# Second layer: VectorE instead of GpSimd makes the three parts of a unit's row maxima

## What was changed

`split` moves from GpSimd's program to VectorE's. There its three operations are placed one by one behind the maxima 0, 1 and 2 of the third step (s == 2), with a new semaphore between them. For the first unit they stand behind the maxima 24, 26 and 28 of the opening stretch. `split` stood ahead of the third step's side work on GpSimd.

```diff
+        m_part = sem("mpart")
 ...
-            def split(u):
-
-                pool.wait_ge(m_copied, u + 1)
-                do(TT(mrest[:, :], mcopy[:, :], mparts[:, u % 2, 0, :], ALU.subtract))
-                do(g.tensor_copy(mparts[:, u % 2, 1, :], mrest[:, :]))
-                TT(mparts[:, u % 2, 2, :], mrest[:, :], mparts[:, u % 2, 1, :], ALU.subtract).then_inc(m_split, 1)
 ...
-            split(0)
 ...
-                    if s == 2 and u + 1 < U:
-                        split(u + 1)
 ...
+            def split(u, step):
+
+                if step == 0:
+                    wait(m_copied, u + 1)
+                    TT(mrest[:, :], mcopy[:, :], mparts[:, u % 2, 0, :], ALU.subtract).then_inc(m_part, 1)
+                elif step == 1:
+                    wait(m_part, 2 * u + 1)
+                    V.tensor_copy(mparts[:, u % 2, 1, :], mrest[:, :]).then_inc(m_part, 1)
+                else:
+                    wait(m_part, 2 * u + 2)
+                    TT(mparts[:, u % 2, 2, :], mrest[:, :], mparts[:, u % 2, 1, :], ALU.subtract).then_inc(m_split, 1)
 ...
                 reduce_max(n)
                 if n >= 8:
                     add(QB * K0 + n - 8)
+                if n >= 24 and n % 2 == 0 and n < 30:
+                    split(0, (n - 24) // 2)
 ...
                     for j in range(4):
                         if u + 2 < U:
                             reduce_max((u + 2) * 16 + s * 4 + j)
+                        if s == 2 and j < 3 and u + 1 < U:
+                            split(u + 1, j)
                         if s == 3 and j == 0 and u:
                             finish(u - 1)
                         next(work)
```

## The computation

```python
qh = q.reshape(b, s, N_QUERY, N_HEAD, D_HEAD)        # 4, 8, 8
kh = k.reshape(b, s, N_HEAD, D_HEAD)
vh = v.reshape(b, s, N_HEAD, D_HEAD)
scores = jnp.einsum('bsqhd,bthd->bqhst', qh, kh) * scale
probs = jax.nn.softmax(scores, axis=-1)
a_dot = jnp.einsum('bqhst,bthd->bsqhd', probs, vh)
...
out = a_dot * (1.0 - w) + a_mem * w
```

## Baseline

| | before |
|---|---|
| time, median of 3 | 2791.12 us (2788.31 to 2795.64) |
| profiled execution, its own time | 2789.84 us |
| its span | 2788.0 us |
| busy over the span | PE 72%, DVE 66%, ACT 46%, POOL 42% |
| second layer's score matmuls (64 units) | 1393.5 to 2490.8 us |

### Profiler output for the unedited kernel

How to read it: one execution, slowest core, us unless ns; L and a number is a source line. 1 busy time by engine, 2 the same in 40 slices (tenths; PEclk the granted TensorE clock), 3 DMA queues, 4 the chain that set the end, 5 groups by cost and what they waited for, 6 DMA issues and landing times. The chain is left out here.

```text
span 2788.0 us, 41511 instructions
## 1 busy us (share of the span) xinstructions
PE 2005.4 (72%) x12156; PEld 978.7 (35%) x12157; DVE 1846.9 (66%) x4102; ACT 1293.1 (46%) x2828; POOL 1170.4 (42%) x1200
## 2 busy tenths in 40 slices
PE   4567777778775499991458788788888888873780
PEld 1233444444443388881112222222222222221450
DVE  3346778777768355552447888888888887853564
ACT  0244444435342266661136766566666666650230
POOL 1212446544455300004443546565565644435480
PEclk7688898899897799995569999999999899986795
DMA  3355554543227576772373223222222212100688
GB/s 104 105 154 175 170 178 156 172 153 99 83 80 228 154 217 217 217 218 88 98 264 85 71 73 94 83 79 76 72 81 70 82 40 60 46 17 9 165 173 261
DMA packets 352588, 346.42 MB, mean 124 GB/s; under 512 B 93356, under 2 KB 321827, under 8 KB 352410
## 3 DMA queue, kind: packets, MB, share of 16 engines
q1 hardware_dynamic: 296746, 231.97, 28.3%
q0 software_dynamic: 43264, 107.56, 12.8%
q10 hardware_dynamic: 12400, 4.74, 0.6%
HBM read 176.64 MB, written 182.50 MB: 129 GB/s over the span
## 5 line engine op out<-in xcount | busy, mean ns | idle before, releaser
L1896 DVE TENSOR_REDUCE negmax_l<-side_l 128x1 f32<-128x512 f32 x1024 | 673.5, 682 | 190.7 <-PE side_l L2143 187.7
L1854 ACT ACTIVATE pt_l<-st_l 128x512 f32<-128x512 f32 x1024 | 552.0, 595 | 315.9 <-PE st_l L2155 309.9
L2143 PE MATMUL side_l<-ks_l,qs_l 48*128 48x512 bf16 x1024 | 358.8, 416 | 89.7 <-DVE negmax_l L1896 71.8
L2155 PE MATMUL st_l<-qs_l,ks_l 51*128 51x512 bf16 x1024 | 342.0, 412 | 74.2 <-DMA qs_l<-mparts_l 65.5
L783 DVE TENSOR_REDUCE negmax_l<-side_l 128x1 f32<-128x384 f32 (+3 forms) x512 | 241.0, 483 | 184.1 <-PE side_l L1111 180.3
L742 ACT ACTIVATE wall<-st_l 128x256 f32<-128x256 f32 (+3 forms) x512 | 200.3, 435 | 260.6 <-PE st_l L1124 250.4
L2163 PE MATMUL pv_l<-pt_l,vb_l 128*32 128x512 f32 x2048 | 298.6, 657 | 12.2 <-ACT oT_l L1764 10.5
L560 POOL DMA_INDIRECT xs_d<-hb_l,gidx x192 | 196.5, 1023 | 96.8 <-issue 56.1
L1110 PE MATMUL side_l<-wall 96*128 96x384 bf16 (+3 forms) x512 | 167.0, 329 | 95.2 <-DVE negmax_l L783 72.7
L1645 POOL DMA_INDIRECT yk_l<-ys_d,gidx x192 | 190.7, 993 | 45.0 <-issue 41.1
L2143 PEld LDWEIGHTS side_l<-ks_l,qs_l 48*128 48x128 bf16 x1024 | 75.2, 96 | 380.0 <-DVE negmax_l L1896 251.0
(11 more groups left out here) (357 smaller groups left out, 4022.5 us busy)
## 6 DMA issues: line engine op xcount, KB each, us to landing
xs_d<-zrow_l POOLq DMA_DIRECT2D x32, 1024.0 KB, 6.0
xin_e<-xs_d SPq DMA_DIRECT2D x64, 512.0 KB, 4.4
ys_d<-y_e SPq DMA_DIRECT2D x64, 512.0 KB, 3.2
wall<-q_stack SPq DMA_DIRECT2D x32, 384.0 KB
qs_l<-q_stack SPq DMA_DIRECT2D x128, 96.0 KB
acc_d<-hb_l POOLq DMA_DIRECT2D x2, 4608.0 KB
wall<-in_L_ffn_w_experts SPq DMA_DIRECT2D x8, 1024.0 KB, 9.6
base_d<-xb_l SPq DMA_DIRECT2D x16, 512.0 KB, 3.3
```

What stands on the lines that cost most here:

```text
L1854: act(pt[:, s % 2, ORDER[o], :], st[:, (g * 4 + o) % 3, :], ACT.Exp, scale=scale).then_inc(exp_done, 1)
L1896: V.tensor_reduce(negmax[:, u % 2, max_col(j), s:s + 1], side[:, n % 3, :], axis=AX.X, op=ALU.max, negate=True).then_inc(items, 1)
L2143: mm(side[:, n % 3, :], qs[k][r:r + RD, h, s * P:(s + 1) * P], ks[k][r:r + RD, :], start=True, stop=True).then_inc(mx_done, 1)
L2155: mm(st[:, n % 3, :], ks[k][r:r + KR, s * P:(s + 1) * P], qs[k][r:r + KR, h, :], start=True, stop=True).then_inc(st_done, 1)
```

## Timing with the edit

Slower: a run takes 6.5% more time than it did.

The changed kernel took 2972.82 us (median of 4 runs, 2969.35 to 2978.14), against 2790.2 us for the kernel before (4 runs): ratio 1.0653, 95% interval 1.0629 to 1.0676. It is 182.6 us slower. The span grew from 2788.0 to 2976.4 us. The score matmuls of the second layer now run from 1404.9 to 2678.6 us in place of 1393.5 to 2490.8, so 176.4 of the 188.4 us of span lie inside that loop.

What follows compares the result with a forecast made beforehand. VectorE was taken as busiest beside TensorE, with the chain from transposed maxima to the next unit's first score as second limit. Adding 103 and 13 us to the kernel before (2790.2 us) gave 2905 us, range 2840 to 2975.

Steps and rivals of the forecast that it cites:

- Which engine sets the time: Second layer's attention loop: VectorE busiest beside TensorE, row-maxima chain a second limit with 65.5 us of waits; GpSimd not limiting.
- How late: At the end of the unit read, the split's rows arrive 4.7 us later, near 1503.4 instead of 1498.8 us.
- What the operations take: VectorE's three added split operations take about 0.27, 0.20 and 0.27 us, 0.74 us a unit, 47 us in all.
- What a prompt unit pays: In 38 of 64 units, where GpSimd had waited for the copy, about 2.7 us is lost each, 103 us.
- VectorE's backlog: Up to three maxima that VectorE works off while TensorE stands at the next unit's first score, 2.0 us.
- What the other units pay: Where GpSimd was late itself, VectorE comes about as late; 0.5 us each for its extra work, 13 us.
- The forecast's two terms: Loop losses: 103 us for 38 early units and 13 us for the others.
- The way to the other side: Loop's 65.5 us of waits, mostly from late GpSimd splits, vanish; VectorE's work fits idle time: about 2740 us; faster 0.07.

## Review

### Why the prediction was right in direction and short in size

**The main cause.** The measured loss of 182.6 us is first of all the split's place in VectorE's queue: the three operations stand behind maxima of the third step, so the rows leave late and TensorE stands idle for them, 186.4 us in place of 65.5. Holding back GpSimd's own split behind VectorE's first maximum of that step, with nothing else changed, cost 103 us. VectorE's three operations alone, on tiles that nobody reads, cost 31 us. With GpSimd's split held back behind the second maximum, and with those three operations added to VectorE, the old kernel took 2986.4 us, 14 us more than the changed one. With the changed kernel's split one step earlier, still on VectorE, 137 us came back.

**Which engine sets the time.** The forecast had a chain (transposed maxima, copy, split, six transfers, next unit's first score) beside VectorE's own work, and held that GpSimd was not the limit. That held. Freeing GpSimd of its 400 us of waits for the copy bought nothing: with the split one step earlier GpSimd is just as free, and that kernel was still 43 us slower than the old one. In the changed kernel GpSimd waited 322.3 us for VectorE's accumulation in place of 47.5.

**How late.** The forecast, from one unit, was 4.7 us more from copy to split's end. Over 64 units the mean rose by 4.1 us, from 2.68 to 6.81; where GpSimd had been prompt (done within 1.7 us of the copy, 38 of the 64 units) it rose by 5.3 us. In the unit that the forecast read, it rose by 4.4 us. This step was nearly right.

**What the operations take.** The forecast gave VectorE's three operations 0.27, 0.20 and 0.27 us, 47 us in all. Those are their medians in the changed kernel too, 270, 204 and 270 ns. But 13 of the 192 took over 1 us, and the sum is 76.5 us, as much as on GpSimd before. The three groups after, in the columns of the page, then the second and third on GpSimd before (the first took 28.3 us):

```profile
L1893 DVE TENSOR_TENSOR mrest_l<-mcopy_l,mparts_l 16x128 f32<-16x128 f32 x64 | 28.3, 442 | 0.0
L1896 DVE CAST mparts_l<-mrest_l 16x128 bf16<-16x128 f32 x64 | 21.9, 342 | 0.0
L1899 DVE TENSOR_TENSOR mparts_l<-mrest_l,mparts_l 16x128 bf16<-16x128 f32 x64 | 26.3, 411 | 0.0
...
L1658 POOL CAST mparts_l<-mrest_l 16x128 bf16<-16x128 f32 x64 | 19.9, 312 | 4.2
L1659 POOL TENSOR_TENSOR mparts_l<-mrest_l,mparts_l 16x128 bf16<-16x128 f32 x64 | 28.9, 451 | 5.2
```

**What a prompt unit pays.** The forecast took off 2.0 us of VectorE's backlog, worked off while TensorE stands, and kept 2.7 us for each of 38 units, 103 us. The 37 prompt units with a unit behind them grew by 3.6 us each, from copy to copy, 133 us. This term was sized too small by 30 us.

**What the other units pay.** Here the step failed: the forecast said that VectorE comes about as late as GpSimd did in the 26 others and charged 0.5 us each, 13 us. In fact their lag rose from 4.48 to 6.95 us and they grew by 2.0 us each, 52 us. With the prompt units that makes 185 us between the first and last copy. The forecast's two terms made 116 us, and its 2905 us lay 68 us below the measured 2972.8, which is inside the range of 2840 to 2975 by 2.2 us only. The direction and the wait were reasoned rightly; that the size still fell inside is owed to the width of the range.

**What was not in the sum.** TensorE did its matmuls more slowly. Of the loop's 177 us, 85 are TensorE's added idle time and 92 its added busy time for the same matmuls. The granted clock over the loop fell from 0.92 to 0.84. Busy time times granted clock is nearly the same before and after, 817 and 823 us, so the clock accounts for nearly all of the 92 us. They are part of the 3.6 and 2.0 us by which the units grew, and not a further cost beside them. A stand shows it, by stages of the changed kernel (window, length, busy us and count of PE, PEld, DVE, ACT, POOL, then granted clock, DMA share, GB/s):

```profile
1497.00:1501.60 4.60, 3.96 (x29) 1.17 (x25) 4.60 (x11) 4.23 (x8) 3.60 (x4) 1.00 0.21 57
1501.60:1506.00 4.40, 0.00 (x0) 0.00 (x0) 3.32 (x7) 0.33 (x1) 1.91 (x2) 1.00 0.39 115
1506.00:1510.00 4.00, 3.88 (x17) 0.61 (x17) 1.08 (x2) 1.54 (x3) 0.00 (x0) 0.58 1.02 342
1510.00:1514.00 4.00, 3.13 (x19) 1.16 (x19) 3.39 (x8) 3.52 (x9) 0.94 (x1) 1.00 0.79 180
```

TensorE did nothing for 4.40 us, and in the 4 us after that the granted clock was 0.58, mostly its lower level of 1.2 GHz, before it was back at 1.00, the level of 2.4 GHz. Eight value matmuls took 1.93 us there, and 1.06 us once the clock was back:

```profile
1507.00 1.93 PE L2170 MATMUL pv_l<-pt_l,vb_l 128*32 128x512 f32 x8
...
1511.26 1.06 PE L2170 MATMUL pv_l<-pt_l,vb_l 128*32 128x512 f32 x8 [0.52 <-ACT oT_l L1755]
```

The Trainium skill describes on its page "TensorE: Matmul & The Clock Gate", in "HAM oscillation — how this bites in real kernels", a matmul kernel in which the wait for each slice of data lets the clock fall, so that the next burst of matmuls starts at the lower clock. The trace agrees, with 0.58 behind the 4.40 us stand. No run held the clock up while the rows came late, so how many of the 92 us lie on the path that sets the end stays open.

**The way to the other side.** The forecast's strongest rival was that late GpSimd splits caused the old waits, that these would vanish, and that VectorE's work would fit its idle time, 2740 us. The old waits did not vanish, since VectorE was later still; 30.6 of the 65.5 us were the waits of the loop's first two changes of unit (18.22 and 12.34 us), and the second of these followed a split that GpSimd ended 1.3 us after its copy, so lateness of GpSimd was not the cause of all of them. The work by itself cost 31 us of time; its operations kept VectorE busy for 87 us there and not for 47.

### What to carry to other kernels

When an operation on a short dependent chain moves to another in-order engine, its place in that queue counts for more than its duration: reckon from the moment its input is ready to the slot in which it stands, and compare that with the moment the consumer asks. Here the three operations took 1.2 us a unit on average on either engine, and their result came 4.1 us later. Do this for the units where the old engine was late as well as for the prompt ones, and add to each stand of TensorE the slower matmuls behind it.

### What the runs showed of the hardware that was not expected

A small operation of VectorE can take ten times its median beside a large one of GpSimd. Of the changed kernel's 192 split operations 13 took over 1 us, 29 of their 76.5 us. One of them, with GpSimd's operation beside it (start us, us):

```profile
2560.42 2.91 DVE L1899 TENSOR_TENSOR mparts_l<-mrest_l,mparts_l 16x128 bf16<-16x128 f32 x1
...
2560.83 2.35 POOL L1711 TENSOR_TENSOR xb_l<-x_l,t_l 128x1024 f32<-128x1024 f32 x1
```

Its median is 270 ns. Ten of the 13 end within 0.2 us of the end of such an operation of GpSimd, and the other three run beside one and into the next. That GpSimd's operation holds VectorE's up was not tried by an edit.

In the changed kernel's loop the same matmuls kept TensorE busy for 92 us more, as much as the added idle time (85 us), at a granted clock of 0.84 in place of 0.92. The old kernel with GpSimd's split held back and three operations added to VectorE shows the same: its loop ran at 0.81 and kept TensorE busy for 1003 us in place of 888.

With the first unit's split alone put back on GpSimd, the second layer's scores began 20.3 us earlier than in the changed kernel (11.7 us of that stood already before any split), but were only 3.9 us ahead two units later: the waits for row transfers were 12.65 and 13.45 us in place of 12.64 and 4.54. The time was the same, 2974.4 and 2972.8 us.

From the end of the split to the first score that needs its rows the changed kernel took 14.5 and 13.7 us in its first two units, and 5.2 to 5.6 us in the four behind them. The stretches (columns as above) show how full the DMA engines were, with a share of 1.02 in the first (all 16 busy) and 0.15 in the second:

```profile
1390.00:1430.00 40.00, 11.80 (x60) 2.49 (x60) 14.29 (x29) 8.70 (x19) 16.65 (x14) 0.63 1.02 355
1450.00:1500.00 50.00, 40.56 (x233) 11.37 (x226) 34.42 (x66) 34.38 (x70) 18.30 (x16) 0.88 0.15 43
```

The 5 us of the middle of the loop are no measure of what the rows take at its opening. That the full DMA engines are the cause was not tried.
